# Second layer of a graph network: ten dense groups of 18, weighted parts by ScalarE, one shared column

## Chip, cores and metric

The kernel runs on one core of a Trainium2 chip. The metric is the device time of one execution in microseconds, the median of several runs. Engines are called PE (TensorE), DVE (VectorE), ACT (ScalarE), POOL (GpSimd) and SP (SyncE, which issues transfers).

## What is computed

Four graph layers follow one another on 3125 nodes of 128 features and 100,000 edges sorted by destination; each adds its result to its input and normalises. The change touches the third of them (`_L2_gnn_ref`, the kernel's second pass over the edges after the attention layer) and a check that is made once at the start:

```python
src_idx, dst_idx = edge_index[0], edge_index[1]
msg = x[src_idx] @ W_neigh * edge_weight[:, None]
agg = jax.ops.segment_sum(msg, dst_idx, num_segments=x.shape[0])
return agg + x @ W_self + b_self
```

The kernel first sums weighted rows of x for each destination node (the tile `weighted`, 128 features by 3200 nodes) and applies W_neigh afterwards.

## The kernel before

**Groups and batches.** The edges are cut into 261 groups of 384 (three chunks of 128). As they are sorted, a group falls on about 12 destination nodes, and a window of 16 node columns (`WIN`) from the group's first node, its base, holds it. `mixed_sum` (L1893 on) takes 18 groups as a batch (`BATCH`), 15 batches, the last with nine groups. Of a batch, the first 8 groups (`DENSE`) are done one way and the other 10 (`GATHER`) another, side by side.

**Dense groups.** For each chunk DVE compares the node numbers with an edge's key (source tile and place in the window) and makes a one-hot `hot_key` of 400 columns (L2020), and three one-hots `hot_low` of 128 columns, each multiplied by one of the three bf16 parts of the weight (L2023). PE multiplies them into `count`, a 128 by 400 block of weighted edge counts: nine matmuls of a group (L2096). From the second group on a tenth product with the identity (L2102) adds what `dense` holds already in the group's window, since windows of neighbours overlap. ACT copies the block back into `dense` (L1958). `dense` is cleared by one ACT copy of a batch (L1949), and when all dense groups are in it, PE multiplies it with x in 25 steps, 50 matmuls in f32 (L2126, `product`), and DVE adds the result to `weighted` (L2053). The product covers `SPAN` = 120 node columns.

**Gathered groups.** ACT copies three columns of source numbers (L1941, `spot`), POOL issues three indirect transfers of 128 rows of x each (L1978), DVE makes a weighted one-hot of 16 columns for each chunk (L2033, `hot`), PE multiplies (L2112, `sums`, two buffers), DVE adds to `weighted` (L2046).

**Order.** Every engine runs a written-out order, in a loop (`Fori`) over batches 0 to 12, with batches 13 and 14 written out behind it. Step j of a batch is, on PE: count group j, then `sums` of gathered group j; behind the steps comes the product, and behind it the `sums` of the last gathered group. On DVE step j is: add the `sums` of group j, make a dense group's one-hots four groups ahead (`PLACES` = 4 buffers), make `hot` j of the next batch; at the end it waits for the product, adds it, adds the last `sums`, and branches back. On ACT step j is: copy `count` j into `dense` (it waits for the identity product), then copy `spot` j of the next batch, which waits for `sums` j. `sums` j on PE waits for the addition of `sums` j-2. DVE makes four dense groups and ten `hot` before the loop begins; ACT clears `dense` for batch 0 meanwhile.

**Registers.** Within the loop nearly each DVE or ACT instruction has an address that depends on the batch, so a register instruction stands ahead of it in the engine's sequencer; an addition at a dynamic column also loads its base with `value_load` (L2041).

**Choice of path.** `window_bases` (L164) works out at the start whether every group fits in its window and every batch in its span; if not, `in_windows` takes a path that goes over all windows (`weigh` instead of `weigh_at_once` in `gnn`).

Of the kernel before, what the change touches and what calls it, by code (L numbers as in the profile page):

```python
# [19 lines left out]
F32, BF16 = mybir.dt.float32, mybir.dt.bfloat16  # L20
# [3 lines left out]
ds = bass.ds  # L24
# [18 lines left out]
BATCH, DENSE, SPAN = 18, 8, 120  # L43
# [120 lines left out]
def window_bases(g, clear):  # L164
# [4 lines left out]
    with g.phase() as ctx:  # L169
# [7 lines left out]
        turned = g.psum(ctx, "turned", [1, GT * P], F32)  # L177
        base_row = g.sbuf(ctx, "base_row", [1, GT * P], F32)
# [4 lines left out]
        late = g.sbuf(ctx, "late", [1, 3, TILES // 3], F32)  # L183
# [29 lines left out]
        def _(dve):  # L213
# [7 lines left out]
            step(nc.vector.tensor_scalar(g.base[:, :], g.base[:, :], float(NODES - WIN), None, ALU.min))  # L221
# [3 lines left out]
            step(nc.vector.tensor_reduce(hi[:, :], dst_m[:, :, :], AX.X, ALU.max))  # L225
            step(nc.vector.tensor_tensor(hi[:, :], hi[:, :], g.base[:, :], ALU.subtract))
# [10 lines left out]
            step(nc.vector.tensor_reduce(latest[:, :], late[:, :, :].rearrange("a j k -> a (j k)"), AX.X, ALU.max))  # L237
# [9 lines left out]
            assert step.n == 22  # L247
# [1645 lines left out]
def mixed_sum(g, cols, x, acc):  # L1893
# [5 lines left out]
    GATHER, PLACES = BATCH - DENSE, 4  # L1899
# [5 lines left out]
    with g.phase(gpsimd_transfers=True) as ctx:  # L1905
# [7 lines left out]
        hot_low = g.sbuf(ctx, "hot_low", [P, PLACES, CHUNKS, PARTS, P], BF16)  # L1913
        dense = g.sbuf(ctx, "dense", [P, TILES, SPAN], F32)
# [4 lines left out]
        sums = [g.psum(ctx, "sums", [P, WIN], F32) for _ in range(2)]  # L1919
# [14 lines left out]
        def _(act):  # L1934
# [9 lines left out]
            def batch(i, dense_groups, next_gathers, next_dense):  # L1944
# [5 lines left out]
                for j in range(max(dense_groups, next_gathers)):  # L1950
# [40 lines left out]
        def _(dve):  # L1991
# [47 lines left out]
            def add_sums(i, j, dense_before, place):  # L2039
# [6 lines left out]
                nc.vector.tensor_tensor(acc[:, 0, ds(base, WIN)], acc[:, 0, ds(base, WIN)], sums[j % 2][:, :],  # L2046
# [9 lines left out]
            def batch(i, dense_groups, gathers, next_dense, next_gathers):  # L2056


                for j in range(max(dense_groups, gathers - 1)):
# [6 lines left out]
                    if j < next_gathers:  # L2066
                        make_hot(i + 1, j, next_dense)
# [5 lines left out]
            for j in range(GATHER):  # L2073
                if j < PLACES:
                    make_dense(0, j)
                make_hot(0, j, DENSE)
# [6 lines left out]
        def _(pe):  # L2083
# [3 lines left out]
            def count_edges(i, j):  # L2087
                if j >= 1:
                    ahead = nc.tensor.value_load(ahead_row[0:1, ds(i, 1), j], min_val=0, max_val=SPAN - WIN)
                pe.wait_ge(dense_made, i * DENSE + j + 1)  # L2090
# [8 lines left out]
                if j >= 1:  # L2099

                    pe.wait_ge(put, i * (DENSE + 1) + j + 2)
                    ins = nc.tensor.matmul(count[j % 2][:, :], g.ident[:, :], dense[:, :, ds(ahead, WIN)],  # L2102
                                           start=False, stop=True)
                ins.then_inc(dense_used, 1)

            def sum_rows(i, j):
# [4 lines left out]
                for c in range(CHUNKS):  # L2111
                    ins = nc.tensor.matmul(sums[j % 2][:, :], rows[:, j, c, :], hot[:, j, c, :],  # L2112
# [253 lines left out]
```

## Time and profile before

| | us |
|---|---|
| median of 3 runs | 3561.18 |
| lowest, highest | 3559.65, 3569.02 |
| the profiled execution | 3556.0 |
| its span on the core | 3554.3 |

The profiled execution is one more run of the kernel, 5.2 us under the median. Its second-layer stage (`mixed_sum`) lies between 2139 and 2701 us of the span. PE is busy for 66% of the whole span, DVE 60%, POOL 52%, ACT 40%; within the stage the shares differ, so it is read by itself. Start times in the rows are microseconds from the span's start; a row of the timeline that ends in "xN" merges N like instructions.

### The profile page before, as it was taken

The numbers are of one execution on the slowest core, as the hardware profiler recorded it, in microseconds if no ns is written. First come the engines' busy times: TensorE is split into PE (matmuls) and PEld (weight loads), VectorE is DVE, ScalarE is ACT, GpSimd is POOL, SyncE is SP. The second block draws the span as 40 slices with busy tenths as digits, with TensorE's granted clock in tenths as the row PEclk, the third lists the DMA queues.
The fourth block names the chain that finished last, engine by engine and source line by source line (L and its number), as shares of the span: only waits on it lengthen the run. The fifth ranks groups of instructions, "written<-read, shape, count | busy, mean of one in ns | idle before, by whom it ended". The sixth has DMA issues, their size and how long they took to land. (4 is left out here: it accounts for less than half of the span.)

```text
span 3554.3 us, 54285 instructions
## 1 busy us (share of the span) xinstructions
PE 2329.1 (66%) x14785; PEld 1431.0 (40%) x14786; DVE 2137.3 (60%) x7027; ACT 1430.5 (40%) x2008; POOL 1848.8 (52%) x1912
## 2 busy tenths in 40 slices
PE   3988879986673562364160007998998488887767
PEld 1444445543241331232140005666666244444437
DVE  7999865566665564366394238778783543444423
ACT  4965589000594782585000002222223344444421
POOL 2000000000677777777777726777772577777760
PEclk9999979998997896698555558899996699999998
DMA  1100011131243342243251112222221322222211
GB/s 40 69 29 2 2 38 46 55 129 75 78 136 91 97 125 69 59 123 89 50 152 21 21 37 65 53 53 53 53 53 39 85 65 65 69 67 64 66 46 41
DMA packets 111973, 228.22 MB, mean 64 GB/s; under 512 B 33702, under 2 KB 70831, under 8 KB 111703
## 3 DMA queue, kind: packets, MB, share of 16 engines
q1 hardware_dynamic: 52374, 148.14, 12.3%
q0 software_dynamic: 58944, 77.06, 10.5%
q8 instruction: 99, 1.62, 0.2%
q14 instruction: 172, 1.40, 0.1%
q10 hardware_dynamic: 384, 0.00, 0.0%
HBM read 187.72 MB, written 37.35 MB: 63 GB/s over the span
## 5 line engine op out<-in xcount | busy, mean ns | idle before, releaser
L1331 POOL DMA_INDIRECT rows<-ranked_rows,where x800 | 770.9, 964 | 250.2 <-issue 239.6
L1768 POOL DMA_INDIRECT rows<-x,source x507 | 509.2, 1004 | 244.8 <-issue 237.8
L1417 DVE MAX8 found_in<-keys 128x8 f32<-128x768 f32 (+1 forms) x400 | 372.1, 986 | 327.0 <-PE keys L1553 318.9
L1978 POOL DMA_INDIRECT rows<-x,spot x435 | 420.4, 966 | 169.8 <-issue 127.7
L1553 PE MATMUL keys<-diagonal,marks 128*128 128x128 bf16 x2500 | 230.1, 246 | 404.5 <-POOL diagonal L1306 240.9
L1884 PE MATMUL product<-whole,x_part 128*128 128x512 bf16 x1725 | 412.8, 386 | 84.9 <-DVE x_part L799 43.8
L1784 ACT CAST whole<-weighted 128x1600 bf16<-128x1600 uint16 x184 | 276.5, 1524 | 367.2 <-DVE weighted L1797 367.0
L1553 PEld LDWEIGHTS keys<-diagonal,marks 128*128 128x128 bf16 x2500 | 173.0, 110 | 463.6 <-POOL diagonal L1306 242.2
L994 PE MATMUL acc<-hop_parts,adj 128*128 128x384 bf16 x1875 | 316.2, 332 | 42.3 <-DVE hop_parts L799 25.7
L2023 DVE TENSOR_SCALAR hot_low<-keys_row,low,weight_part 128x128 bf16<-128x128 int16 x1044 | 278.8, 330 | 6.8 <-issue 6.8
L1884 PEld LDWEIGHTS product<-whole,x_part 128*128 128x128 bf16 x1725 | 170.2, 100 | 262.1 <-ACT whole L1784 49.4
L1577 ACT ACTIVATE below<-score,their_scores 128x1664 bf16<-128x1664 f32 (+1 forms) x150 | 243.0, 1620 | 53.4 <-PE rank L1541 53.3
L1813 DVE TENSOR_TENSOR by_type<-by_type,sums 128x128 f32 x169 | 48.7, 288 | 352.7 <-PE sums L1873 337.6
L994 PEld LDWEIGHTS acc<-hop_parts,adj 128*128 x1875 | 185.9, 99 | 172.3 <-issue 56.1
L520 DVE TENSOR_SCALAR hot_key<-keys_row,key 128x400 bf16<-128x400 int16 x783 | 249.7, 319 | 4.0 <-PEq L119 1.3
L1580 ACT ACTIVATE squares<-below 128x1664 bf16<-128x1664 bf16 (+1 forms) x150 | 230.4, 1536 | 4.7
L1529 PE MATMUL rank<-below,minus_half 128*128 128x512 bf16 (+1 forms) x525 | 198.3, 381 | 39.2 <-ACT squares L1580 39.0
L2096 PE MATMUL count<-hot_key,hot_low 128*128 128x400 bf16 x1044 | 199.4, 337 | 17.7 <-DVE hot_low L2023 11.8
L574 PE MATMUL count<-hot_key,hot_low 128*128 128x400 bf16 x783 | 175.4, 332 | 47.8 <-DVE hot_low L522 21.8
L1291 POOL MEMSET later<- 128x128 bf16 x1 | 0.2, 204 | 393.3 <-POOLq L119 393.3
L951 POOL MEMSET a_diag<- 128x8 f32 x1 | 0.1, 104 | 391.1 <-POOLq L119 391.1
L1873 PE MATMUL sums<-hot,rows 128*128 128x128 f32 x1014 | 152.8, 288 | 74.8 <-DMA rows<-x,source 72.4
(294 smaller groups left out, 4424.4 us busy)
## 6 DMA issues: line engine op xcount, KB each, us to landing
marks<-edge_marks SPq DMA_DIRECT2D x100, 800.0 KB
edge_marks<-mark SPq DMA_DIRECT2D x25, 800.0 KB, 3.2
rows<-ranked_rows,where POOLq DMA_INDIRECT x800
type_codes<-code SPq DMA_DIRECT2D x23, 400.0 KB, 2.4
weighted<-type_codes SPq DMA_DIRECT2D x23, 400.0 KB, 3.2
rows<-x,source POOLq DMA_INDIRECT x507, 2.6
rows<-x,spot POOLq DMA_INDIRECT x435, 2.6
score<-neighbour_scores SPq DMA_DIRECT2D x4, 832.0 KB, 5.5
```

Source lines behind the costliest of these rows:

```text
L520: nc.vector.tensor_scalar(hot_key[:, b, c, :], g.keys_row[:, 0:KEYS], key[:, n, c:c + 1], None, ALU.is_equal)
L994: ins = nc.tensor.matmul(acc[b][:, :], adj[:, k, ds((i * UN + b) * P, P)], h[hop % 2][:, k, :], start=(k == 0), stop=(k == TILES - 1))
L1331: pool.indirect_dma_start(rows[:, h % 2, t, k, :], None, att.ranked[h], bass.IndirectOffsetOnAxis(ap=where[:, h, t, k:k + 1], axis=0))\
L1417: nc.vector.max(found_in[:, n % 2, p * TOPK:(p + 1) * TOPK], keys[p % 2][:, 0:(b - a) * P])\
L1553: ins = nc.tensor.matmul(keys[p % 2][:, (c - a) * P:(c - a + 1) * P], marks[:, n % RING, c, :], diagonal[:, h % 2, c, :].bitcast(BF16), st ...
L1577: nc.scalar.activation(below[:, m % 2, 0:n], score[:, lo * P:hi * P], ACT.Sign, scale=-1.0, bias=att.theirs[:, t, h:h + 1]).then_inc(signe ...
L1580: nc.scalar.activation(squares[:, m % 2, 0:n], below[:, m % 2, 0:n], ACT.Square).then_inc(squared, 1)
L1768: pool.indirect_dma_start(rows[:, k % RING, c, :], None, x, bass.IndirectOffsetOnAxis(ap=cols["source"][:, n, c:c + 1], axis=0))\
L1784: nc.scalar.copy(whole[:, q % 2, :, :, r, :].rearrange("p t g w -> p (t g) w"), digit[r % 2].rearrange("p (a w) -> p a w", w=WIN)).then_in ...
L1884: ins = nc.tensor.matmul(product[q % 2][:, :], x_part[:, t, j, :], whole[:, q % 2, t, :, :, :].rearrange("p g r w -> p (g r w)"), start=(t ...
L1978: pool.indirect_dma_start(rows[:, j, c, :], None, x, bass.IndirectOffsetOnAxis(ap=spot[:, j, c:c + 1], axis=0))\
L2023: ins = nc.vector.tensor_scalar(hot_low[:, j % PLACES, c, part, :], g.keys_row[:, 0:P], cols["low"][:, ds(i * BATCH + j, 1), c], weight_pa ...
```

## The change

Ten groups of a batch are dense and eight gathered; the span is 128 columns. A dense group has ten buffers (`PLACES` = `DENSE`), so DVE makes group j of the next batch in step j, a whole batch ahead. DVE makes the first weighted part of `hot_low` and a plain one-hot `hot_plain`; ACT makes parts 1 and 2 from the plain one by six activations with a per-partition scale (`weigh_parts`), for group j-2 of the next batch in step j (`LAG` = 2), the last two behind the steps, and for all ten groups of batch 0 ahead of the loop. PE waits for `parts_made` instead of `dense_made`. The identity product covers only the first column of the window (`shared` = 1), 25 columns instead of 400. In `window_bases` bases are capped at 3125 instead of 3109, and one more check (the highest node of a group is not above the next group's base) goes into the choice of path: one DVE operation and three transposes more.

```diff
-BATCH, DENSE, SPAN = 18, 8, 120
+BATCH, DENSE, SPAN = 18, 10, 128
...
-            step(nc.vector.tensor_scalar(g.base[:, :], g.base[:, :], float(NODES - WIN), None, ALU.min))
+            step(nc.vector.tensor_scalar(g.base[:, :], g.base[:, :], float(NODES), None, ALU.min))
...
-            step(nc.vector.tensor_reduce(hi[:, :], dst_m[:, :, :], AX.X, ALU.max))
-            step(nc.vector.tensor_tensor(hi[:, :], hi[:, :], g.base[:, :], ALU.subtract))
+            step(nc.vector.tensor_reduce(top[:, :], dst_m[:, :, :], AX.X, ALU.max))
+            step(nc.vector.tensor_tensor(hi[:, :], top[:, :], g.base[:, :], ALU.subtract))
...
+            step(nc.vector.tensor_tensor(checks[:, TILES // 3 * 3:], top_turned[:, 0:GROUPS - 1], base_row[:, 1:GROUPS],
+                                         ALU.subtract))
+            step(nc.vector.tensor_reduce(latest[:, :], checks[:, :], AX.X, ALU.max))
...
                 nc.tensor.transpose(turned[:, t * P:(t + 1) * P], g.base[:, t:t + 1], g.ident[:, :])
+                nc.tensor.transpose(top_turned[:, t * P:(t + 1) * P], top[:, t:t + 1], g.ident[:, :])
...
     nc = g.nc
-    GATHER, PLACES = BATCH - DENSE, 4
...
         hot_low = g.sbuf(ctx, "hot_low", [P, PLACES, CHUNKS, PARTS, P], BF16)
+
+        hot_plain = g.sbuf(ctx, "hot_plain", [P, PLACES, CHUNKS, P], BF16)
+        parts_made = g.sem(ctx, "parts_made")
+        LAG = 2
...
+            def weigh_parts(i, j):
+                act.wait_ge(dense_made, i * DENSE + j + 1)
+                for c in range(CHUNKS):
+                    for part in range(1, PARTS):
+                        ins = nc.scalar.activation(hot_low[:, j % PLACES, c, part, :], hot_plain[:, j % PLACES, c, :],
+                                                   ACT.Copy, scale=weight_part[:, part, ds(i * BATCH + j, 1), c])
+                ins.then_inc(parts_made, 1)
+
+            def batch(i, dense_groups, next_gathers, next_dense, next_dense_groups):
...
-                    if j < next_gathers:
+                    if j < min(next_gathers, GATHER - 1):
                         stage(i + 1, j, next_dense)
+                    if LAG <= j < next_dense_groups + LAG:
+                        weigh_parts(i + 1, j - LAG)
+                for j in range(max(max(dense_groups, next_gathers), LAG) - LAG, next_dense_groups):
+                    weigh_parts(i + 1, j)
+                if next_gathers == GATHER:
+                    stage(i + 1, GATHER - 1, next_dense)
 
             for j in range(GATHER):
                 stage(0, j, DENSE)
             act.wait_ge(ready, 1)
+            for j in range(DENSE):
+                weigh_parts(0, j)
             with act.Fori(0, BATCHES - 2) as i:
-                batch(i, DENSE, GATHER, DENSE)
-            batch(BATCHES - 2, DENSE, LAST, LAST_DENSE)
-            batch(BATCHES - 1, LAST_DENSE, 0, 0)
+                batch(i, DENSE, GATHER, DENSE, DENSE)
+            batch(BATCHES - 2, DENSE, LAST, LAST_DENSE, LAST_DENSE)
+            batch(BATCHES - 1, LAST_DENSE, 0, 0, 0)
...
                     nc.vector.tensor_scalar(hot_key[:, j % PLACES, c, :], g.keys_row[:, 0:KEYS],
                                             cols["key"][:, ds(i * BATCH + j, 1), c], None, ALU.is_equal)
-                    for part in range(PARTS):
-                        ins = nc.vector.tensor_scalar(hot_low[:, j % PLACES, c, part, :], g.keys_row[:, 0:P],
-                                                      cols["low"][:, ds(i * BATCH + j, 1), c],
-                                                      weight_part[:, part, ds(i * BATCH + j, 1), c],
-                                                      ALU.is_equal, ALU.mult)
+                    nc.vector.tensor_scalar(hot_low[:, j % PLACES, c, 0, :], g.keys_row[:, 0:P],
+                                            cols["low"][:, ds(i * BATCH + j, 1), c],
+                                            weight_part[:, 0, ds(i * BATCH + j, 1), c], ALU.is_equal, ALU.mult)
+                    ins = nc.vector.tensor_scalar(hot_plain[:, j % PLACES, c, :], g.keys_row[:, 0:P],
+                                                  cols["low"][:, ds(i * BATCH + j, 1), c], None, ALU.is_equal)
                 ins.then_inc(dense_made, 1)
...
-                    if j < next_gathers:
+                    if j < min(next_gathers, gathers - 1):
                         make_hot(i + 1, j, next_dense)
...
+            for j in range(max(GATHER, PLACES)):
                 if j < PLACES:
                     make_dense(0, j)
-                make_hot(0, j, DENSE)
+                if j < GATHER:
+                    make_hot(0, j, DENSE)
...
-                pe.wait_ge(dense_made, i * DENSE + j + 1)
+                pe.wait_ge(parts_made, i * DENSE + j + 1)
...
 
                     pe.wait_ge(put, i * (DENSE + 1) + j + 2)
-                    ins = nc.tensor.matmul(count[j % 2][:, :], g.ident[:, :], dense[:, :, ds(ahead, WIN)],
-                                           start=False, stop=True)
+                    ins = nc.tensor.matmul(
+                        count[j % 2][:, :].rearrange("p (t w) -> p t w", w=WIN)[:, :, 0:shared], g.ident[:, :],
+                        dense[:, :, ds(ahead, shared)], start=False, stop=True)
                 ins.then_inc(dense_used, 1)
...
-                mixed_sum(g, cols, x2, weighted)
+                mixed_sum(g, cols, x2, weighted, 1)
 
```

## Rows read from the trace of the kernel before

**Rows 1.** The page, part 1: busy time, share and instructions of each engine

```profile
PE 2329.1 (66%) x14785; PEld 1431.0 (40%) x14786; DVE 2137.3 (60%) x7027; ACT 1430.5 (40%) x2008; POOL 1848.8 (52%) x1912
```

**Rows 2.** Stretches of the stage: busy time by engine, clock, DMA, GB/s

```profile
2146.40:2163.50 17.10, 11.08 (x43) 6.44 (x43) 17.10 (x78) 4.59 (x6) 13.14 (x14) 0.69 0.23 60
2185.80:2674.10 488.30, 436.97 (x2548) 324.14 (x2548) 390.17 (x1797) 110.67 (x244) 371.01 (x385) 0.91 0.21 53
```

**Rows 3.** The clearing copy L1949 in batches 1 to 13, durations, first and last start

```profile
L1949 ACT COPY dense<-zeros x13: 2692/2692/2693, 2195.7 to 2645.7; 128x3000 f32<-128x3000 f32 x13
```

**Rows 4.** Waits from 2186 to 2680 us: total, times, longest

```profile
POOL rows L1978 <- issue: 114.6, 376, 0.3
PEld sums L2112 <- DVE weighted L2046: 71.6, 68, 3.0
```

**Rows 5.** Timeline of batch 8 into batch 9: start, us, engine, line

```profile
2485.07 1.46 PE L2112 MATMUL sums<-hot,rows 128*128 128x16 f32 x6 [2.74 <-DVE weighted L2046]
...
2486.37 8.34 PE L2126 MATMUL product<-dense,rows_x 128*128 128x120 f32 x50
...
2495.89 2.69 ACT L1949 COPY dense<-zeros 128x3000 f32<-128x3000 f32 x1 [0.28 <-issue]
...
2500.70 0.17 DVE L2046 TENSOR_TENSOR weighted<-weighted,sums 128x16 f32 x1 [3.79 <-issue]
```

**Rows 6.** DVE's loop branch L2077 and its first instruction after it

```profile
L2077 DVEq COMPARE_BRANCH  x1: 63/63/63, 2496.6 to 2496.6; - x1
L2077 DVEq FUSED_REGOPS  x1: 85/85/85, 2499.7 to 2499.7; - x1
```

**Rows 7.** DVE's sequencer: L2018 once a step, register instructions of one dense group

```profile
L2018 DVEq ALU_OP  x3: 40/40/40, 2505.0 to 2511.6; - x3
...
L2023 DVEq FUSED_REGOPS  x9: 53/57/65, 2505.2 to 2506.5; - x9
```

**Rows 8.** Timeline of the opening: DVE's first groups and addition, PE's first counts

```profile
2146.40 0.32 DVE L2020 TENSOR_SCALAR hot_key<-keys_row,key 128x400 bf16<-128x400 int16 x1 [0.15 <-DVE weight_part L2008]
...
2149.15 0.67 DVE L2033 TENSOR_SCALAR hot<-keys_row,place,weight 128x16 f32<-128x16 int16 x3
...
2163.50 0.15 DVE L2046 TENSOR_TENSOR weighted<-weighted,sums 128x16 f32 x1
...
2149.36 3.18 PE L2096 MATMUL count<-hot_key,hot_low 128*128 128x400 bf16 x9 [11.82 <-DVE hot_low L2023]
2152.34 1.30 PE L2112 MATMUL sums<-hot,rows 128*128 128x16 f32 x6
```

**Rows 9.** Timeline near 120 us (first layer): one-scalar one-hots, scaled copies on ACT

```profile
121.38 0.69 ACT L606 ACTIVATE hot_code<-hot_low,power 128x128 bf16<-128x128 bf16 x2
121.97 0.47 ACT L624 CAST adj<-count 128x400 f32 x1
...
120.11 0.32 DVE L520 TENSOR_SCALAR hot_key<-keys_row,key 128x400 bf16<-128x400 int16 x1
120.34 0.25 DVE L522 TENSOR_SCALAR hot_low<-keys_row,low 128x128 bf16<-128x128 int16 x1
120.51 0.32 DVE L526 TENSOR_SCALAR hot_code<-keys_row,low,power 128x128 bf16<-128x128 int16 x1
```

**Rows 10.** Timeline of PE in the last batch: one count, one identity product, the product

```profile
2687.95 1.68 PE L2096 MATMUL count<-hot_key,hot_low 128*128 128x400 bf16 x9
2689.46 0.83 PE L2102 MATMUL count<-dense,ident 128*128 x2
2690.14 0.74 PE L2112 MATMUL sums<-hot,rows 128*128 128x16 f32 x6
...
2693.74 5.84 PE L2126 MATMUL product<-dense,rows_x 128*128 128x120 f32 x50
```

**Rows 11.** Two stretches with their clock: between products, and about one's start

```profile
2454.10:2484.80 30.70, 26.98 (x167) 18.27 (x165) 23.01 (x108) 8.34 (x18) 23.39 (x25) 1.00 0.21 54
...
2484.80:2491.60 6.80, 6.53 (x30) 6.53 (x31) 6.80 (x34) 0.19 (x1) 5.18 (x6) 0.50 0.18 49
```

More of the change, by code:

```diff
@@ L177, in window_bases @@
         turned = g.psum(ctx, "turned", [1, GT * P], F32)
+        top = g.sbuf(ctx, "top", [P, GT], F32)
+        top_turned = g.psum(ctx, "top_turned", [1, GT * P], F32)
         base_row = g.sbuf(ctx, "base_row", [1, GT * P], F32)
@@ L182, in window_bases @@
         zero = g.sbuf(ctx, "zero", [P, 1], F32)
-        late = g.sbuf(ctx, "late", [1, 3, TILES // 3], F32)
+        checks = g.sbuf(ctx, "checks", [1, TILES // 3 * 3 + GROUPS - 1], F32)
+        late = checks[:, 0:TILES // 3 * 3].rearrange("a (j k) -> a j k", j=3)
         latest = g.sbuf(ctx, "latest", [1, 1], F32)
@@ L236, in _ @@
                 step(nc.vector.tensor_tensor(late[:, j, :], g.tile_ends[:, j, :], after[:, :, 0], ALU.subtract))
-            step(nc.vector.tensor_reduce(latest[:, :], late[:, :, :].rearrange("a j k -> a (j k)"), AX.X, ALU.max))
+            step(nc.vector.tensor_tensor(checks[:, TILES // 3 * 3:], top_turned[:, 0:GROUPS - 1], base_row[:, 1:GROUPS],
+                                         ALU.subtract))
+            step(nc.vector.tensor_reduce(latest[:, :], checks[:, :], AX.X, ALU.max))
             step(nc.vector.tensor_scalar(latest[:, :], latest[:, :], 0.0, None, ALU.is_gt))
@@ L246, in _ @@
             step(nc.vector.tensor_scalar(g.wide[:, :], base_row[:, 0:1], 1.0, None, ALU.min))
-            assert step.n == 22
+            assert step.n == 23
         @block.tensor
@@ L1890, in _, with mixed_sum @@
                         sum_rows(k)
-def mixed_sum(g, cols, x, acc):
+def mixed_sum(g, cols, x, acc, shared):
     nc = g.nc
-    GATHER, PLACES = BATCH - DENSE, 4
+    GATHER, PLACES = BATCH - DENSE, DENSE
     SHORT = GROUPS - (PADDED - BATCH)
@@ L1918, in mixed_sum @@
         count = [g.psum(ctx, "count", [P, KEYS], F32) for _ in range(2)]
-        sums = [g.psum(ctx, "sums", [P, WIN], F32) for _ in range(2)]
+        SUMS = 2 if GATHER % 2 == 0 else 3
+        assert GATHER % SUMS == 0
+        sums = [g.psum(ctx, "sums", [P, WIN], F32) for _ in range(SUMS)]
         product = g.psum(ctx, "product", [P, SPAN], F32)
@@ L1942, in stage @@
                   .then_inc(staged, 1)
-            def batch(i, dense_groups, next_gathers, next_dense):
+            def weigh_parts(i, j):
[6 more added lines that the diff above has]
+            def batch(i, dense_groups, next_gathers, next_dense, next_dense_groups):
                 act.wait_ge(multiplied, i + 1)
@@ L2045, in add_sums @@
                 dve.wait_ge(added, i * ADDS + place + 2)
-                nc.vector.tensor_tensor(acc[:, 0, ds(base, WIN)], acc[:, 0, ds(base, WIN)], sums[j % 2][:, :],
+                nc.vector.tensor_tensor(acc[:, 0, ds(base, WIN)], acc[:, 0, ds(base, WIN)], sums[j % SUMS][:, :],
                                         ALU.add).then_inc(added, 1)
@@ L2071, in batch @@
                     make_hot(i + 1, gathers - 1, next_dense)
-            for j in range(GATHER):
+            for j in range(max(GATHER, PLACES)):
                 if j < PLACES:
                     make_dense(0, j)
-                make_hot(0, j, DENSE)
+                if j < GATHER:
+                    make_hot(0, j, DENSE)
             with dve.Fori(0, BATCHES - 2) as i:
@@ L2111, in sum_rows @@
                 for c in range(CHUNKS):
-                    ins = nc.tensor.matmul(sums[j % 2][:, :], rows[:, j, c, :], hot[:, j, c, :],
+                    ins = nc.tensor.matmul(sums[j % SUMS][:, :], rows[:, j, c, :], hot[:, j, c, :],
                                            start=(c == 0), stop=(c == CHUNKS - 1))
@@ L2322, in weigh @@
                 group_keys(g, cols)
-                mixed_sum(g, cols, x2, weighted)
+                mixed_sum(g, cols, x2, weighted, WIN)
             def weigh_at_once():
```

1 line of the change is left out of this document (removed).

## The prediction

> **What bounds it now.** I read the page's first part (no engine is near full over the span [rows 1]), then the stage alone by stretches [rows 2], its period, the waits, and one batch in order of time. The clearing copy of ACT starts once a batch, 13 times from 2195.7 to 2645.7: a period of 37.5 us [rows 3]. Two loops fill it. POOL issues 30 transfers a batch, each 0.96 busy (371.01 over 385 [rows 2]) with 0.30 behind it [rows 4], and waits for little else once it runs; at some 1.25 each that is the whole period. The other loop goes over DVE and PE. PE's `sums` wait for DVE's additions 68 times [rows 4]. In time [rows 5]: the product starts at 2486.37 and takes 8.34; DVE adds it, branches, and its first addition of the next batch is at 2500.70, 14.3 after the product's start. Of that 3.1 is the branch (2496.6 to 2499.7 [rows 6]). Then come steps of 3.3 each [rows 7] until the last `sums` let the next product start.
>
> **What the edits take and give.**
>
> *Gathers.* 24 transfers a batch instead of 30: 24 x 1.25 = 30 us. POOL stops being a bound; nobody else gains by that alone.
>
> *DVE, one group.* A step costs the engine 3.4 now (2.75 for the dense group, 0.6 for `hot`, as the 17.1 of the opening less four groups leaves 6.1 for ten, 0.1 for the addition [rows 8]) and its sequencer 3.3: L2018 comes once a step, three times in 6.6 us [rows 7]. Within a group the nine register instructions of L2023 and two of the three of L2020 between them take 1.3 us for ten intervals, 0.134 an instruction pair [rows 7]. The change removes six two-scalar one-hots of a group and adds three one-scalar ones: for the sequencer 3 pairs less, 3.3 - 0.4 = **2.9 us**; for the engine -6 x 0.23 + 3 x 0.17 = -0.87. (A group takes 2149.15 - 2146.40 = 2.75 [rows 8]; less three `hot_key` at 0.23 [rows 9] that is 0.23 for each of nine two-scalar one-hots; a one-scalar one takes 0.17, 120.34 to 120.51 [rows 9].) That makes 1.88 a group and 2.5 a step. The sequencer is the slower one, so a step is 2.9. Three steps of ten have no addition and no `hot`: 1.9.
>
> *ACT, one group.* Six scaled copies. Two of them take 121.38 to 121.97, 0.30 each [rows 9]: 1.8 a group, 18 us a batch, plus 10 x 0.5 of copies out of `count` (0.47 for a like one [rows 9]), eight small ones and a clearing copy of 2.69 x 128/120 = 2.9. About 28 of the period: busy, not the bound by itself. But these copies now stand in order with the one that PE waits for. PE's own new wait, for the scaled parts, is met a batch ahead, so its queue does not stand behind it. The last `spot` and the last `hot` of a batch stay where they were in time, behind the product.
>
> *PE, one group.* The identity product takes 0.70 of PE (2689.46 to 2690.14 [rows 10]); with 25 columns it is two short f32 matmuls. Nearest row: six f32 matmuls of 16 columns take 0.6 to 0.7 [rows 10], so 0.2. A step is 1.5 + 0.2 + 0.6 = 2.3 instead of 2.8. Ten of them and a product: less than now only by 1 us, as there are two groups more. The wider product (128 for 120) I cost at nothing: 50 weight loads and matmuls pace it; at worst 128/120, 0.4 to 0.5 us.
>
> *The new chain.* Counted from a product's start: first addition 14.3; the addition of step 6 at 14.3 + 6 x 2.9 = 31.7; dense group 6 of the next batch is made 2.2 later (0.1, 1.88 and the end of the last instruction), 33.9; ACT scales it in step 8, 1.9 with its wait, 35.8; only then, in step 9, can it copy the tenth `count` into `dense`, 0.5; the product starts at **36.6** with the handoffs. So with a product of 8.3 the new period is 36.6, merely 0.9 less: the wait of PE on DVE's additions is replaced by DVE, then ACT, then PE.
>
> *The product's length.* It isn't fixed. Ahead of its last `sums` PE stood idle for 2.74 [rows 5], the granted clock was 0.50 from 2484.8 to 2491.6 [rows 11], and it took 8.34; in the last batch, without that wait, it takes 5.84 [rows 10]. In the new order PE also idles about 3 us ahead of it. Where the clock still holds, the period is 36.6 - 2.5 = 34.1. Since the period is no longer 37.5, where in PE's work the clock falls will differ from batch to batch; I take the middle, 35.4, and keep 34.1 and 36.6 as ends. Twelve periods: 12 x (35.4 - 37.5) = **-25**, ends -41 and -11.
>
> *The opening.* Now DVE makes four dense groups and ten `hot`, 2146.4 to 2163.5 [rows 8], while ACT clears and PE counts. The new prefill is 10 x 1.88 + 8 x 0.6 = 23.6, to 2170.0. ACT can't clear before it has scaled all ten: it starts to clear at 2172.0, ends at 2174.9, and PE's first identity product comes at 2175.5. The second addition follows at 2177.1; to the one of step 6 it is 5 x 2.9 more, and 1.3 for `sums` and counts at the low clock after so long an idle (six `sums` and nine counts take 1.30 and 3.18 at the opening [rows 8], 0.74 and 1.68 later [rows 10]): 2192.9. With 2.2, 1.9 and 0.5 product 0 starts at 2197.5 instead of 2185.8 (where the stretch in [rows 2] begins), **+12** (ends +9, +15).
>
> *The rest.* Batch 13 has no branch before it is left and only four groups to prepare; PE paces it at 32 instead of 37.5: **-5.5** (ends -8, -2). Batch 14: three shorter identity products, 3 x 0.5, less some of it in waits, **-1**. In `window_bases` one DVE operation and three transposes lie on the path at the start: **+1** (0 to 2). The new checks I evaluated on the inputs: the widest ten groups span 111 columns, the limit is 112, and no group's top exceeds the next base; so the fast path is kept, and that the change falls into the other path is left out of the chances.
>
> **Sum**: -25 + 12 - 5.5 - 1 + 1 = -18.5. From 3556.0 this gives 3537.5; the profiled execution lies 5.2 under the median of the runs, so **3542**. By the ends alone: 3520 to 3564.
>
> **Rivals.**
>
> *A. ACT pays for its branch* (3565; 13%). DVE's loop pays 3.1 a batch [rows 6], ACT's does not: its clearing copy follows the last small one after an idle of 0.28 [rows 5]. ACT's body grows from some 90 instructions to some 230 (my count: 60 scaled copies and a register instruction for each); DVE's has about 360. If 230 is too long as well, ACT clears 3.1 later. Its own chain is then the longer one: clearing from 12.9 after the product's start, first identity product 16.4, nine steps of 2.2 to 2.5 (0.4 + 0.1 + 1.8 and handoffs), product at 37.3. Twelve periods give -2 instead of -25: 3542 + 23 = 3565. Against: a body shorter than DVE's. The Trainium skill (Runtime: NRT & Kernel Launch, Instruction fetch mechanics) says that a taken branch whose target is outside the sequencer's present window of code has to fetch it before it goes on. DVE's gap and ACT's lack of one agree with that; how long a body may be for ACT no row shows.
>
> *B. DVE's branch costs nothing any more* (3505; 13%). DVE's body becomes 40 instructions shorter. Should its branch no longer be refetched, 3.1 of the chain go: period 32.3, 12 x -5.2 = -62 instead of -25: 3505. Against: 320 are still far more than ACT's 90.
>
> *C. The low clock spreads over the counting steps* (3587, slower; 12%). PE is busy 437 of 488 us now [rows 2], and for the 30.7 us between two products the clock stays at 1.00 [rows 11]. New: 2.3 of 2.9 in a step, with fewer columns. At the low clock nine counts take 3.2 instead of 1.7 [rows 8, 10] and the step 4.6. The point from which it decides is one more stretch at the low clock in each batch; if it is as long as the present one, 6.8 [rows 11], it costs 6.8 x (1 - 2.9/4.6) = 2.6 over the 36.6 of a product at the low clock: a period of 39.2, 12 x 1.7 = +20 instead of -25, 3542 + 45 = 3587. Against: PE never idles for 2 us within the steps.
>
> **Chances.** Forecast 62%, A 13%, B 13%, C 12%. A measurement of this kernel tells about 0.3% (10.7 us) from no change, so faster means under 3550.5. Four fifths of the forecast's own case lie there, the rest within; B is all faster, A within, C slower: faster 0.63, same 0.24, slower 0.13. The range 3500 to 3574 takes in the ends, A and B, and leaves out C.
>
> **What would show it.** Right: clearing copies 34 to 37 apart; L2018 2.9 apart within a batch; DVE's branch gap still 3; ACT waiting for DVE ahead of the scaled copies of the seventh group; PE idle about 3 ahead of the product, waiting for ACT's copy into `dense`; first product near 2198; POOL waiting for `spot`. Wrong: a gap of 3 behind ACT's branch (A), none behind DVE's (B), a mean clock of the stage below 0.8 (C), or ACT's scaled copies at 0.4 instead of 0.3, which would make ACT the bound at 12 x 4 us more.

## The result, and the profile after

The changed kernel takes 3480.21 us (median of four runs, 3474.21 to 3482.02), the kernel before 3564.7 beside it: a ratio of 0.9764 with an interval of 0.9752 to 0.9777, 84 us faster. The forecast was 3542 with a range of 3500 to 3574: right in sign, 62 us short in size, and the time lies below the range. The profiled execution took 3474.21, its span 3472.5.

The page's parts 1 and 3 of the changed kernel, q14 being the queue that brings the engines' code:

```profile
PE 2264.7 (65%) x14928; PEld 1395.4 (40%) x14929; DVE 2076.8 (60%) x6820; ACT 1685.3 (49%) x2872; POOL 1767.7 (51%) x1828
q14 instruction: 112, 0.92, 0.1%
```

Beside [rows 1] DVE has 60 us less work, ACT 255 more, PE 64 less. None of this says where the end comes from, so the stage by itself, from the first product to the fourteenth (columns as in [rows 2]):

```profile
2199.70:2596.30 396.60, 365.83 (x2678) 283.67 (x2678) 322.15 (x1553) 334.31 (x1007) 291.95 (x308) 1.00 0.18 51
```

The granted clock is 1.00 instead of 0.91 [rows 2], and PE is busy 28.1 of each 30.6 us. The clearing copy, which [rows 3] shows for the kernel before:

```profile
L1971 ACT COPY dense<-zeros x14: 2858/2859/2860, 2206.7 to 2602.2; 128x3200 f32<-128x3200 f32 x14
```

From 2206.7 to the next-to-last at 2573.7 it comes every 30.6 us, where it came every 37.5. By the starts of the products the 82 us of span divide so: product 0 starts at 2199.7 instead of 2185.8, +13.9; products 0 to 12 lie 367.2 apart instead of 450.5, **-83.3**; the next two intervals are 29.4 and 15.5 instead of 38.1 and 19.3, -8.7 and -3.8. The sum is -81.9.

One batch in order of time (as [rows 5]):

```profile
2291.63 5.85 PE L2158 MATMUL product<-dense,rows_x 128*128 128x128 f32 x50 [1.41 <-ACT dense L1980]
...
2297.70 0.29 DVE L2083 TENSOR_TENSOR weighted<-weighted,product 128x128 f32 x1 [3.04 <-PE product L2158]
...
2298.59 2.86 ACT L1971 COPY dense<-zeros 128x3200 f32<-128x3200 f32 x1 [0.20 <-issue]
...
2300.69 0.17 DVE L2076 TENSOR_TENSOR weighted<-weighted,sums 128x16 f32 x1 [1.03 <-PE sums L2144]
...
2302.18 0.40 PE L2133 MATMUL count<-dense,ident 128*128 x2 [0.49 <-ACT dense L1980]
...
2303.69 0.20 DVE L2076 TENSOR_TENSOR weighted<-weighted,sums 128x16 f32 x1
...
2306.31 1.86 ACT L1962 ACTIVATE hot_low<-hot_plain,weight_part 128x128 bf16<-128x128 bf16 x6
```

Two things are gone. The product takes 5.85 instead of 8.34. And DVE's first addition of the next batch comes 9.1 after the product's start instead of 14.3: 2.5 of that is the product, and the rest is the loop's branch, shown by DVE's sequencer (beside [rows 6]):

```profile
L2108 DVEq COMPARE_BRANCH  x1: 56/56/56, 2299.4 to 2299.4; - x1
L2108 DVEq FUSED_REGOPS  x1: 85/85/85, 2299.7 to 2299.7; - x1
```

The gap of 3.1 is 0.27 to 0.31 in all twelve passes, and from 2199 to 2582 no packet passes q14; before it was five a batch, 172 in all against 112. The waits from 2199.7 to 2566.9 (total, times, longest):

```profile
DVE weighted L2083 <- PE product L2158: 36.6, 12, 3.2
ACT dense L1980 <- PE count L2133: 27.9, 24, 1.8
...
PE product L2158 <- ACT dense L1980: 16.9, 12, 1.4
POOL rows L2008 <- ACT spot L1955: 13.4, 11, 5.2
```

DVE waits for PE, ACT waits for PE, and PE itself waits 1.4 a batch for ACT's last copy into `dense`. PE paces the loop, though it has 2.5 of idle a batch left. POOL is a close second: its 24 transfers at 0.95 busy and 0.30 of issue take 30.1.

### The profile page after: what moved, and what is told of

It is laid out like the page before. It is cut to its first block and busy times, and to the rows that moved or that the text cites. A ratio compares the mean times of both kernels' runs of the same rounds, so it can differ in the third digit from the quotient of the medians.

```text
span 3472.5 us, 55511 instructions
## 1 busy us (share of the span) xinstructions
PE 2264.7 (65%) x14928; PEld 1395.4 (40%) x14929; DVE 2076.8 (60%) x6820; ACT 1685.3 (49%) x2872; POOL 1767.7 (51%) x1828
## 5 line engine op out<-in xcount | busy, mean ns | idle before, releaser
L2008 POOL DMA_INDIRECT rows<-x,spot x351 | 334.2, 952 | 158.5 <-issue 102.5
L1962 ACT ACTIVATE hot_low<-hot_plain,weight_part 128x128 bf16<-128x128 bf16 x864 | 265.1, 391 | 12.8 <-DVE hot_plain L2055 12.3
L2127 PE MATMUL count<-hot_key,hot_low 128*128 128x400 bf16 x1296 | 247.9, 337 | 20.2 <-ACT hot_low L1962 12.9
L581 PE MATMUL count<-hot_key,hot_low 128*128 128x400 bf16 x783 | 175.2, 332 | 47.8 <-DVE hot_low L529 20.3
```

The costliest lines, as they stand in the source:

```text
L1962: ins = nc.scalar.activation(hot_low[:, j % PLACES, c, part, :], hot_plain[:, j % PLACES, c, :], ACT.Copy, scale=weight_part[:, part, ds(i ...
L2008: pool.indirect_dma_start(rows[:, j, c, :], None, x, bass.IndirectOffsetOnAxis(ap=spot[:, j, c:c + 1], axis=0))\
L2127: ins = nc.tensor.matmul(count[j % 2][:, :], hot_low[:, j % PLACES, c, part, :], hot_key[:, j % PLACES, c, :], start=(c == 0 and part == 0 ...
```

## Experiments

**Is it the length of DVE's loop?** A loop body is counted by the instructions of one pass: 360 before, 290 now (the expectations say 291). Two kernels lengthen it with increments of a semaphore that nobody reads, 0.093 us each, 32 in pad32 and 69 in pad69:

```diff
+                for _ in range(32):
+                    dve.sem_inc(spare, 1)
                 add_product(i, gathers - 1)
```

> The changed kernel with 32 semaphore increments more in the loop body of DVE, ahead of the addition of the product, where DVE waits 3.05 us a batch for PE: 291 + 32 = 323 instructions, about the length I had counted for the changed kernel in the prediction. An increment takes 0.093, so they last 3.0 us and fill a wait. Theory 1 (the gain came mainly because DVE's loop body became short enough that its branch fetches no code): nothing is added if 323 is still short enough (3480, period 30.6 to 31), else the branch gap of 3, the second stall of 0.9 and a product at 1.2 GHz come back: period 35 to 37, 3540 to 3565. Theory 2 (the period follows the 24 transfers of POOL) and theory 3 (it follows the work taken from DVE and PE, whatever the code's length): 3480, no gap, either way.

> The same with 69 increments: 360 instructions, the length of the kernel before. The increments last 6.4 us, 3.4 more than the wait that covers them. Theory 1: a branch gap of 3 and fetches in every batch are back, and the product may fall to 1.2 GHz; period 30.6 + 3.4 + 4 = 38, or 40.5 with a slow product; total 3575 to 3610. Theories 2 and 3: no gap, no fetches, period at most 34, total at most 3525.

pad32: 3474.2 us, ratio 0.9758 [0.9742, 0.9775], gap 0.29, period 30.6: 322 instructions cost nothing. pad69: 3555.3, ratio 0.9988 [0.9978, 0.9997], 20 under the range expected by theory 1: the gap is 2.8 to 3.1, q14 has 174 packets, the period is mostly 36.6 to 37.1 (expected 38 or more), and seven of its products take 7.3 to 7.5, the others 5.85. Theories 2 and 3 are out: with work, transfers and identity product as in the changed kernel, it lost its whole gain. Of the 6.4 that a batch grew, 3.4 are by estimate the increments themselves (69 at 0.093, less the 3.0 of DVE's wait that they fill), which leaves 3.0 for the gap.

**The same instructions in a longer loop.** unroll2 runs DVE's loop over two batches a pass.

```diff
-            with dve.Fori(0, BATCHES - 2) as i:
-                batch(i, DENSE, GATHER, DENSE, GATHER)
+            with dve.Fori(0, (BATCHES - 3) // 2) as k:
+                batch(k * 2, DENSE, GATHER, DENSE, GATHER)
+                batch(k * 2 + 1, DENSE, GATHER, DENSE, GATHER)
+            batch(BATCHES - 3, DENSE, GATHER, DENSE, GATHER)
```

> The changed kernel with DVE's loop over two batches a pass (the body is written out twice, some 580 instructions; what is executed is the same but for half of the branches). Theory 1: code is fetched in every pass, and the branch gap of 3 or more comes once in two batches, the second stall of 0.9 as well; periods alternate between 30.6 and 34.5 to 37: six passes, +24 to +38 us, total 3504 to 3518. If the stall comes at every block of code that is newly reached and not at branches alone, more. Theories 2 and 3: 3480, nothing changes.

3491.6, ratio 0.9819 [0.9803, 0.9835], 17 more than pad32 beside it (expected 24 to 38, for six gaps; there are five), so the total is below the range expected. A period with a branch is 33.6, one without 30.6, so a gap costs **3.0**, and code reached in sequence costs nothing. The 0.9 for a second stall isn't there; where the product behind the gap was slow (7.3 to 7.5, three times), the next period grew by 1.5.

**Which part of the change needs which?** Three kernels undo one part each, one undoes two. parts_dve lets DVE make all three parts again, so that ACT scales nothing and PE waits for `dense_made`:

```diff
-                    nc.vector.tensor_scalar(hot_low[:, j % PLACES, c, 0, :], g.keys_row[:, 0:P],
...
+                    for part in range(PARTS):
+                        ins = nc.vector.tensor_scalar(hot_low[:, j % PLACES, c, part, :], g.keys_row[:, 0:P],
```

ident_wide has the first of these edits, dense8 the second, dense8_wide both:

```diff
-                mixed_sum(g, cols, x2, weighted, 1)
+                mixed_sum(g, cols, x2, weighted, WIN)
...
-BATCH, DENSE, SPAN = 18, 10, 128
+BATCH, DENSE, SPAN = 18, 8, 120
```

> The changed kernel with all three weighted one-hot parts made by DVE again (ten dense groups, narrow identity product, no scaled copies on ACT); some 420 instructions in DVE's body. Theory 1: gap of 3 and fetches are back. From the product's start 14.3 to the first addition, 7 steps of 3.45 and three of 2.75 to the end of DVE's work, 46.7, less the 8.3 of the product: period 38.4, total about 3480 + 13 x 7.8 - 10 (opening, where ACT no longer scales) = 3570. Theory 3 (work alone, no code effect): 34.4, total 3520. Theory 2 (transfers alone decide): 30.6, total 3480 or less.

> The changed kernel with the identity product of full width again (16 columns of each of 25 tiles instead of one). Theory 1 (with DVE's code held, PE paces the loop: 28.1 busy of a period of 30.6): the identity product takes 0.8 instead of 0.30 to 0.40, nine times a batch: period 30.6 + 9 x 0.45 = 34.6, total 3480 + 13 x 4 = 3532. Theory 2 (POOL's 24 transfers pace it, 30.2 of 30.6) or theory 4 (DVE paces it, 2.5 a step): less than half of that, total under 3505.

> The changed kernel with eight dense groups of 18 as before (SPAN 120, 30 transfers a batch), scaled parts by ACT and one shared column kept. DVE's body stays short, so it has no branch gap. Theory 1 says that the branch was one of two bounds: POOL's 30 transfers of 1.25 still need 37.5 a batch, so 3545 to 3565, no gain. Theory 5 (the branch alone was the bound, POOL's transfers were not): period 33 to 34, total 3500 to 3515. Either way no code is fetched in the loop and the product runs at 2.4 GHz unless PE idles long ahead of it.

> The same with the identity product of full width: the kernel before plus scaled parts by ACT alone. Theory 1: POOL paces it, 37.5, 3545 to 3565, as without the narrow product. Theory 5: period 35, total 3525.

| kernel | us | ratio | gap | period | product |
|---|---|---|---|---|---|
| parts_dve | 3565.9 | 1.0017 [1.0007, 1.0027] | 2.8 to 3.1 | 37.5 | 5.85 |
| ident_wide | 3515.2 | 0.9859 [0.9833, 0.9885] | 0.27 | 33.4 | 5.85 |
| dense8 | 3552.2 | 0.9981 [0.9970, 0.9991] | 0.27 | 37.6 | mostly 8.5 to 8.8 |
| dense8_wide | 3547.4 | 0.9963 [0.9951, 0.9976] | 0.27 | 37.5 | mostly 8.4 to 8.7 |

ident_wide tells how far PE paces the new loop. Its stretch from the first to the fourteenth product (PE busy second):

```profile
2205.90:2639.20 433.30, 418.29 (x2678) 296.47 (x2678) 332.58 (x1547) 348.59 (x1007) 292.00 (x307) 1.00 0.18 47
```

PE is busy 418 of 433. Over the thirteen batches of this stretch that is 32.2 a batch instead of the 28.1 of the changed kernel, 4.0 more, just what nine identity products at 0.45 make. But the period grew by 2.7 only, since PE's idle fell from 2.4 to 1.2 a batch (the wait ahead of the product from 1.4 to 0.7). So in the changed kernel PE sets the pace, but with 1.3 of idle a batch that longer products could fill, 0.7 of it the wait for ACT's last copy; the forecast of 4 had left that out. dense8 has no branch gap and gained almost nothing. Its waits from 2258.9 to 2672.7:

```profile
POOL rows L2008 <- issue: 100.2, 329, 0.3
...
PE sums L2144 <- DMA rows<-x,spot: 60.2, 48, 3.1
```

PE waits for gathered rows in nearly every batch (48 waits in eleven batches): POOL's 30 transfers need 37.5, and the time stays there whatever DVE and ACT do. Theory 5 is out. All four came within 5 of what theory 1 expected but ident_wide, which is 17 lower. In parts_dve the product takes 5.85 in spite of the gap: PE waits 3.7 for DVE early in the batch and only 0.7 ahead of the product. Its total came out partly by luck, as the expectation had a slow product of 8.3 and a period of 38.4.

**Length or place?** The next version, meant to be faster, brought the gap back with a loop of 290:

```diff
+                if 2 <= j < GATHER + 1:
+                    add_sums(0, j - 2, DENSE, j - 2)
+            for j in range(DENSE):
+                make_dense(1, j)
...
+            add_product(0, GATHER - 1)
...
-            with dve.Fori(0, BATCHES - 2) as i:
+            with dve.Fori(1, BATCHES - 2) as i:
```

Batch 0 is so written out ahead of DVE's loop; ACT has the order of near5, below.

> A version that should beat both: ACT clears first in the opening and scales each group three ahead of its use instead of a batch ahead, and DVE adds the sums of the first batch between the groups that it prepares. By theory 1 the opening of 2199.7 for the first product shrinks to about 2180 (PE follows DVE's 2.5 a group from 2147, last group made 2171, scaled 2173, counted, put and multiplied from 2177 to 2180; POOL's 21 transfers ahead of it end at 2175), and the period stays 30.6: total 3460. If the period is bound by DVE or ACT instead of PE, or if ACT's scaling next to use makes PE wait, the period rises by 1 to 2 and eats all of it: 3475 to 3485.

3484.3, ratio 0.9788 [0.9765, 0.9811], where 3460 was expected. The first product starts at 2193, not 2180, as DVE prepares two batches before it adds the first product (PE waits 7.9 for that addition), and the gap is 2.8 to 3.1 in every pass. So length alone is not it: 322 is held, 290 isn't. What differs is where the loop lies. A packet of q14 is 0.92 MB / 112 = 8.2 kB. The Trainium skill (Perfetto Trace Analysis, The 4-stage abstract model) gives an instruction 64 bytes; by that figure a packet is, as an estimate, 128 instructions. Independently of that I tried pieces of 64, 128, 256 and 512 instructions, one to eight of them held, on the starts and lengths of the ten loops so far; two sorts were left: three pieces of 128, or one of 512. One kernel tells them apart, and one turns it round on the kernel before:

```diff
+            if shared == WIN:
+                for _ in range(72):
+                    dve.sem_inc(spare, 1)
             batch(BATCHES - 2, DENSE, GATHER, LAST_DENSE, LAST)
```

`shared == WIN` holds for the fallback path alone, whose copy of the code stands ahead of the one that runs and is never run itself. before_shift30 is the kernel before with 30 of them in the same place.

> The changed kernel with 72 semaphore increments more in DVE's program behind the loop of the path that is never taken (the copy of the code for a fallback), which stands ahead of the path that runs. Nothing that is executed differs; the loop that runs, 290 instructions, lies 72 instructions further on. Theory 1a (code is held in pieces of 128 instructions, those of the fetches of 8192 bytes, and a loop is held while it touches no more than three; from the loops so far the changed kernel's loop starts 32 to 47 into a piece, so it reaches 337 of 384): moved to 104 to 119 it touches a fourth piece, the gap of 3 is back in every batch; 12 x 3 and some products at 1.2 to 2.4 GHz: 3515 to 3540. Theory 1b (length alone decides, between 322 and 358) or 1c (one piece of 512 instructions, whose edge must not lie in the loop): no gap, 3480.

> The kernel before, with 30 increments more in the same place behind the loop that is never run. Its loop has 360 instructions and by theory 1a moves from 101 to 116 into a piece to 3 to 18: it then touches three pieces, up to 378 of 384. Theory 1a: no gap and no fetches in the loop of a kernel that otherwise is the kernel before. POOL's 30 transfers still need 37.5 a batch, so the time hardly falls: 3545 to 3560 (its first batches may be shorter, until POOL has used its lead). Theory 1b or 1c: the gap of 3 stays, nothing changes. Theory 5 (the gap was the kernel's only bound): 3520.

shift72: **3530.9 us**, ratio 0.9911 [0.9894, 0.9927], 51 us slower than the changed kernel, though not one instruction that runs in the stage differs. Two of its branches with what follows them, and its q14 packets:

```profile
L2109 DVEq COMPARE_BRANCH  x2: 63/63/63, 2422.3 to 2457.4; - x2
L2109 DVEq FUSED_REGOPS  x2: 85/85/85, 2425.1 to 2460.1; - x2
```

```profile
q14 instruction: 173, 1.42, 0.1%
```

2.8 from branch to next instruction, 61 packets more, five a pass. Products 0 to 12 lie 420.7 apart instead of 367.2, 53.5 more: 12 gaps of 3.0 make 36, and the eight slow ones of the products 0 to 11 (7.3 to 8.8 instead of 5.85) sum to 16.5.

before_shift30: 3566.3, ratio 1.0012 [1.0002, 1.0021], 6 above the range expected. The gap is gone (0.27), q14 has 110 packets instead of 172, and the time doesn't fall, for POOL's transfers hold the period at 38. Its branches, PE's wait from 2220.4 to 2638.8, and a stretch:

```profile
L2078 DVEq COMPARE_BRANCH  x2: 56/56/56, 2419.6 to 2459.5; - x2
L2078 DVEq FUSED_REGOPS  x2: 85/85/85, 2419.8 to 2459.8; - x2
```

```profile
PE sums L2116 <- DMA rows<-x,spot: 50.6, 48, 3.3
```

```profile
2260.00:2600.00 340.00, 291.70 (x1755) 216.40 (x1753) 263.32 (x1221) 76.88 (x170) 258.38 (x268) 0.92 0.20 52
```

Only the second batch was short, 32.4, until POOL's lead was used. The period is 38.0 rather than 37.5 because that is POOL's own pace in this kernel: 268 transfers in 340.00 are 1.27 each, 38.0 for 30. The kernel before has the same pace, 385 in 488.30 [rows 2] (1.27), while its products come 37.5 apart. So there the loop over DVE and PE was the shorter by a little, POOL used up a lead that it had from the opening, and PE waited for gathered rows in seven places only:

```profile
PE sums L2112 <- DVE weighted L2046: 29.1, 24, 2.7
PE sums L2112 <- DMA rows<-x,spot: 10.0, 7, 2.9
```

All loops follow, with the start as an instruction's number in DVE's program as built. The place in a piece of 128 is the start plus an offset that no run shows; 21 to 36 fits every row. With all eleven rows, three pieces of 128 is the only one left of the sorts tried:

| kernel | start | length | place | pieces touched | gap |
|---|---|---|---|---|---|
| changed, ident_wide | 5003 | 290 | 32 to 47 | 3 | 0.27 |
| pad32 | 5099 | 322 | 0 to 15 | 3 | 0.29 |
| dense8, dense8_wide | 4989 | 288 | 18 to 33 | 3 | 0.27 |
| before_shift30 | 5102 | 360 | 3 to 18 | 3 | 0.27 |
| near5 and its variants | 4988 | 290 | 17 to 32 | 3 | 0.27 |
| before | 5072 | 360 | 101 to 116 | 4 | 2.8 to 3.4 |
| pad69 | 5210 | 359 | 111 to 126 | 4 | 2.8 to 3.1 |
| open_both | 5339 | 290 | 112 to 127 | 4 | 2.8 to 3.1 |
| shift72 | 5075 | 290 | 104 to 119 | 4 | 2.8 to 3.0 |
| parts_dve | 5165 | 380 | 66 to 81 | 4 | 2.8 to 3.1 |
| unroll2 | 5459 | 578 | 104 to 119 | 6 | 2.8 to 3.0 |

shift72, before_shift30 and near5 were forecast from the others and came out so. What a piece physically is, these runs don't show; that three pieces of 128 fit is a finding of place, not of its cause.

**A faster version.** near5 has five places for dense groups instead of ten, lets ACT scale three groups ahead, and places DVE's loop by 30 increments in the path that is never run, as in before_shift30.

```diff
-    GATHER, PLACES = BATCH - DENSE, DENSE
+    GATHER, PLACES = BATCH - DENSE, DENSE // 2
...
-                    if LAG <= j < next_dense_groups + LAG:
-                        weigh_parts(i + 1, j - LAG)
+                    if j + EARLY < dense_groups:
+                        weigh_parts(i, j + EARLY)
...
-            for j in range(DENSE):
+            for j in range(EARLY):
                 weigh_parts(0, j)
```

> The changed kernel with a shorter opening: five places for dense groups instead of ten, ACT scaling a group three ahead of its use instead of a batch ahead, so that ACT clears before it scales the opening's groups, and the running loop of DVE placed by 30 increments in the path never taken so that it touches three pieces (17 to 32 into one). Theory 1a: no gap, period 30.6. DVE prepares 5 groups and 8 hot in 14.2 us, the first product starts at 2185 instead of 2199.7: 3466. If ACT's scaling next to its use makes PE wait, the period is 31 to 32 and the total 3472 to 3485; if the placing fails, 3 a batch on top.

**3450.2 us**, ratio 0.9696 [0.9680, 0.9712]: 111 faster than before, 30 faster than the changed kernel. That is 16 less than expected: the first product starts at 2181.3 instead of 2185, and the period is 0.8 shorter. ACT's timeline in the opening of near5:

```profile
2153.19 1.86 ACT L1963 ACTIVATE hot_low<-hot_plain,weight_part 128x128 bf16<-128x128 bf16 x6 [0.64 <-DVE hot_plain L2056]
2154.97 2.84 ACT L1972 COPY dense<-zeros 128x3200 f32<-128x3200 f32 x1
```

It clears at 2155.0, where the changed kernel, after ten groups, cleared at 2171.6. The waits of near5 from 2211.2 to 2539.2:

```profile
POOL rows L2009 <- issue: 75.9, 249, 0.3
...
PE product L2162 <- ACT dense L1981: 8.1, 12, 0.7
```

```profile
2211.20:2539.20 328.00, 309.46 (x2267) 239.95 (x2267) 280.85 (x1355) 281.44 (x870) 248.46 (x262) 1.00 0.20 52
```

The period is 29.8, not 30.6: PE waits 0.7 ahead of the product instead of 1.4, and is busy for 309 of 328. POOL waits for hardly anything but its own issue: 262 transfers in 328.00 are 1.25 each, 30.05 for 24. That is a little more than the period, but PE waits for no gathered rows yet, since POOL still has a lead from the opening. So PE sets the 29.8, and POOL would be the bound of a longer loop.

open_both, with the same order on ACT but ten places, prices the gap once more: its period is 31.4 to 32.0, so there the gap costs about 1.8 instead of 3.0, and all its products take 5.85. So what a gap costs differs with the order around it.

**Why the product is slow or fast.** near5 again, with 12, 20 or 32 small copies that delay only the last copy into `dense`:

```diff
+                        if j == DENSE - 1:
+                            for k in range(12):
+                                nc.scalar.copy(small[:, k:k + 1], zeros[0:1, k:k + 1])
                         nc.scalar.copy(dense[:, :, ds(ahead, WIN)],
```

> The version near5 (period 29.8, product 5.85 long, PE idle 0.7 ahead of it) with twelve copies of one element on ACT ahead of the last copy into dense, which PE's product waits for: at 0.1 to 0.19 each PE is idle 1.2 to 2.3 us longer, 1.9 to 3.0 in all, and nothing else is changed. Theory 6 (an idle of PE ahead of the product is what lets TensorE's clock fall from 2.4 to 1.2 GHz in it): product 7.3 to 8.8 long in many batches, so the period grows by the copies and 1.5 to 3 more: 32.5 to 35, total 3485 to 3515. Rival (the clock fell in the kernel before for its mix of work, not for the idle): product 5.85 throughout, period 31 to 32.1, total 3466 to 3480.

> near5 with 20 small copies ahead of the last copy into dense. Twelve made PE's idle 1.7 instead of 0.68, 0.085 each, so 20 make it 2.4. Theory 6 (the idle lets the clock fall): as in the runs with 2.0 to 2.1 of idle, some products 7.3 to 8.8: period 31.5 to 34, total 3475 to 3500. Rival (the mix of work in the kernel before, not the idle): 5.85 throughout, period 31.5, total 3472.

> near5 with 32 small copies, PE idle 3.4 ahead of the product. Theory 6: 7.5 to 8.8 in nearly all batches, period 34 to 35.5, total 3505 to 3525. Rival: 5.85 throughout, period 32.5, total 3485.

| kernel | us | ratio | PE idle ahead | product |
|---|---|---|---|---|
| near5 | 3450.2 | 0.9696 [0.9680, 0.9712] | 0.68 | 5.85, all |
| idle2 | 3460.8 | 0.9714 [0.9688, 0.9740] | 1.70 | 5.85, all |
| idle20 | 3481.5 | 0.9783 [0.9760, 0.9806] | 2.44 | 5.85 or 7.48, nearly in turns |
| idle32 | 3514.2 | 0.9873 [0.9845, 0.9899] | 3.56 | 7.3 to 7.5, the first 8.6 |

Two products of idle20 and the stretches of both (the granted clock is the third number from the end), then those of idle32:

```profile
2346.70 5.85 PE L2166 MATMUL product<-dense,rows_x 128*128 128x128 f32 x50 [2.42 <-ACT dense L1985]
...
2378.31 7.48 PE L2166 MATMUL product<-dense,rows_x 128*128 128x128 f32 x50 [2.45 <-ACT dense L1985]
```

```profile
2346.70:2352.50 5.80, 5.80 (x52) 5.80 (x53) 2.05 (x11) 5.21 (x18) 4.51 (x5) 1.00 0.21 57
2378.30:2385.80 7.50, 7.49 (x53) 7.50 (x53) 2.03 (x11) 5.21 (x18) 4.49 (x5) 0.77 0.21 52
```

```profile
2422.70:2426.20 3.50, 0.02 (x1) 0.02 (x1) 3.50 (x18) 3.50 (x34) 2.59 (x4) 0.97 0.22 56
2426.20:2433.60 7.40, 7.40 (x53) 7.40 (x53) 0.88 (x5) 5.18 (x18) 3.65 (x4) 0.78 0.18 44
```

The same 50 matmuls at 1.00 take 5.85; at 0.77 on the mean, 2.4 GHz for a part and 1.2 for the rest, 7.48. PE's work is the same and only the small copies were added, so the idle that they make is the cause, and the rival (the mix of work) is out. idle2 came out at 3461, below what either side expected, and its products of 5.85 were the rival's forecast. By itself it told nothing: its copies came 0.085 apart, not 0.1 to 0.19, so the idle was 1.7 and not 1.9 to 3.0.

## Why the prediction was right in sign and wrong in size

1. **POOL no bound any more**: right, and weightier than I said. I gave fewer transfers nothing by themselves, true, but dense8 and before_shift30 show that without them nothing else counts either: the loop over DVE and PE stood at 37.5 and POOL's transfers at 37.5 to 38.0, and both had to go. I took 1.25 for a transfer, which made 30 of them the period; the rows give 1.27 and 38.0.
2. **DVE's branch gap of 3.1 stays**: wrong, and this is the step that failed. The period of 35.4 contains it, rival B (13%) does not. I judged by length, "320 still far more than ACT's 90". The count was off (290: the 30 plain one-hots have no register instruction), but pad32 with 322 is held too, and the kernel before itself with 360 when moved. Place and length together decide, by the number of pieces that the loop touches. The runs showed a gap of 0.27 in place of 3.1. The kernel that I forecast exists: shift72, gap and all, takes 3531, against 3542.
3. **The product at 8.3 or 5.84, half and half**: the coupling to PE's idle was right, but I took the middle of it while the gap was what made the idle long. With the gap gone the idle is 1.4 and all products take 5.85; with it (shift72) nine of fifteen are slow. One mistake was thus paid for twice: 3.1 for the gap and 1.2 for the product (7.07 in the middle, 5.85 measured) are 4.3 of the 4.8 by which 35.4 missed 30.6.
4. **DVE's step of 2.9, bound by its sequencer**: too long. I took three pairs off; with six register instructions gone the same 0.134 gives, as an estimate, 2.5. L2048 comes five times from 2303.6 to 2314.2, 2.65 a step, and later 2.6 and less, as DVE catches up with PE. The 1.88 for a dense group was right (0.62 a chunk).
5. **The chain over DVE, ACT, PE**: formed only where the gap was. ACT waited for `hot_plain` 95 times in shift72, 81 times in pad69 and 40 times in unroll2, and in the changed kernel's loop never. There PE's own steps of 2.33 (forecast 2.3) and ACT's last copies set the pace. ACT's six scaled copies take 1.86 (1.8), and its loop of 229 branches in 0.24, so rival A didn't occur.
6. **The opening**, +12: +13.9, by the mechanism given: ACT scaled ten groups and cleared at 2171.6 (forecast 2172.0). **Batch 13**, -5.5: -8.7. **Batch 14**, -1: -3.8, of which 2.3 is product 13 at 5.85 instead of 8.2. The +1 for `window_bases` no run shows: the stage's first `hot_key` starts at 2146.0 in the changed kernel and at 2151.0 in ident_wide, which has the same check, so the start scatters by more than that.
7. Rival C, the clock over the counting steps, didn't occur: 1.00 throughout. Rival B gave 3505, for it kept the product at the middle length and DVE's step at 2.9: its mechanism was right and its size was 25 short. The chances for same and slower were also summed a little off: the shares give 0.25 and 0.12, not 0.24 and 0.13.

The Trainium skill (Runtime: NRT & Kernel Launch, Instruction fetch mechanics) says that a taken branch to outside the window held has to wait for a fetch; the gaps agree. It puts the window at two blocks of 16 KiB, 256 instructions each. Here the packets are 8.2 kB and only three pieces of 128 fit all eleven rows, and the measurement decides.

What each part is worth, by the runs: the place of the code and the idle that it brought 51 us (shift72 to the changed kernel), ACT's share of the one-hots 35 with the gap in both (parts_dve to shift72), the narrow identity product 35 (ident_wide), fewer transfers, with the two more dense groups that replace them, 72 (dense8). They don't add up to 84, as each is worth this only with the others in place.

## What to carry to other kernels

When a loop's branch shows a gap of 3 us and code packets in every pass, check where the loop starts as well as how long it is: code that never runs, put ahead of it, can close the gap, and any edit may open or close it by chance. So compare two versions of a kernel only after reading the branch gap in both. And before pricing an edit, list every loop that stands at the period (here POOL's and DVE's): removing one of them shows as nothing until the other is gone too. Work out each engine's own pace from its count in a stretch, for an engine can be slower than the period while it still has a lead, as POOL was in the kernel before and in near5.

## What was not expected of the hardware

- 72 instructions in a path that never runs cost 51 us (3480 to 3531), by moving a loop of 290 instructions from three pieces of code to four.
- The gap is the same 2.8 to 3.1 for bodies of 290, 359, 380 and 578 instructions (in the kernel before, with 360, it is 3.3 to 3.4 twice); code reached in sequence cost nothing (unroll2: 30.6 for the batch without a branch).
- PE idle 0.7 to 1.7 ahead of the product, in near5, idle2 and the changed kernel: always 5.85. At 2.0 to 2.1, once 2.4 (shift72, pad69): 5.85 in some batches, 7.3 to 8.8 in others. At 2.4 (idle20): 5.85 and 7.48 nearly in turns, with all else equal. At 3.6 (idle32): always slow. In the kernel before, 2.4 to 2.9 of idle ahead of the last `sums` went with 8.2 to 8.7.
- A copy of one element on ACT takes 0.185 in its record, but twenty of them follow each other less than 0.1 apart.
